# Rebuilding the stretch ahead of the first K product: conditioning softmax, norm of batch 0, adaptive-norm columns, place of V

**Profiler page.** The page is one execution under the profiler, slowest core; times in us unless marked ns, Lnnn a source line. Parts: engine busy times, 40 slices in busy tenths (PEclk is TensorE's granted clock), DMA queues, the critical chain, the costliest instruction groups (busy, mean ns, idle before and its releaser), DMA issues.

```text
span 1506.4 us, 17955 instructions
## 1 busy us (share of the span) xinstructions
PE 1462.9 (97%) x6414; PEld 1182.7 (79%) x6414; DVE 842.6 (56%) x1476; ACT 619.8 (41%) x1251; POOL 872.0 (58%) x903
## 2 busy tenths in 40 slices
PE   4799999999999999999999999999999999999998
PEld 1277888887888888888888888888887888888886
DVE  5667766546464554646455464668753276642225
ACT  1046656535353443635345262534634222422121
POOL 2876978468392557838345783745667455642300
PEclk9999999999999999999999999999999999999999
DMA  8457746577653735656373575748472424151002
GB/s 323 150 148 202 247 113 214 143 242 196 203 178 126 243 112 180 202 190 204 123 231 122 170 228 165 228 136 258 120 207 100 112 80 158 50 189 46 11 0 56
DMA packets 211322, 241.33 MB, mean 160 GB/s; under 512 B 11537, under 2 KB 142673, under 8 KB 208665
## 3 DMA queue, kind: packets, MB, share of 16 engines
q1 hardware_dynamic: 174368, 173.06, 37.3%
q10 hardware_dynamic: 36864, 67.13, 13.5%
HBM read 152.00 MB, written 88.14 MB: 159 GB/s over the span
## 4 chain that ended last, share of the span: by engine, by line
PE 83%; DVE 5%; POOL 5%; ACT 3%; issue 2%; DMA 1%; ACTq 1%; SPq 0%; DVEq 0%; POOLq 0%
PE ps_m L1270 60%; PE ps_s L1270 21%; POOL probT L770 2%; DVE raw L987 1%; POOL prob L764 1%; DVE stats L1039 1%; DMA raw<-x_mid 1%; ACT prob L933 1%; PE ps_m L1278 1%; DVE prob L1161 1%; ACTq L890 1%; POOL W L678 1%; ACT ps_m L900 0%; POOL acc L735 0%; ACT xT L880 0%
## 5 line engine op out<-in xcount | busy, mean ns | idle before, releaser
L770 POOL TENSOR_TENSOR probT<-probT 128x512 fp32r<-128x512 f32 x256 | 324.8, 1300 | 306.1 <-ACT probT L953 305.5
L1270 PE MATMUL ps_m<-xT,W 128*128 128x512 f32 x1536 | 360.0, 390 | 0.4 <-DVE xT L1103 0.3
L1270 PEld LDWEIGHTS ps_m<-xT,W 128*128 128x128 f32 x1536 | 288.5, 188 | 61.3 <-DVE xT L1103 1.5
L882 ACT ACTIVATE QK<-ps_m,cols 128x512 fp32r<-128x512 f32 x128 | 88.0, 693 | 269.8 <-PE ps_m L1270 269.7
L764 POOL TENSOR_SCALAR prob<-prob,row_inv 128x512 f32<-128x512 f32 x256 | 173.7, 696 | 29.2 <-DVE row_inv L1156 28.4
L933 ACT ACTIVATE prob<-ps_s,neg_max 128x512 f32<-128x512 f32 x256 | 172.6, 688 | 41.2 <-DVE neg_max L1151 29.7
L1270 PE MATMUL ps_s<-QK 128*128 128x512 f32 x768 | 186.4, 391 | 3.0 <-DVE QK L1105 2.0
L1270 PE MATMUL ps_m<-probT,V 128*128 128x512 f32 x768 | 185.7, 390 | 1.6 <-POOL probT L770 1.6
L1161 DVE STREAM_TRANSPOSE prob<-prob 128x512 f32<-128x512 f32 x256 | 166.2, 687 | 25.6 <-POOL prob L764 24.8
L1105 DVE SCALAR_TENSOR_TENSOR QK<-ps_m,cols,QK 128x512 fp32r<-128x512 f32 x128 | 95.5, 747 | 151.5 <-ACT QK L882 151.4
L1270 PE MATMUL ps_m<-W,O 128*128 128x512 f32 x768 | 177.9, 390 | 1.7 <-DVE acc L1147 1.7
(11 more groups left out here) (145 smaller groups left out, 1373.4 us busy)
## 6 DMA issues: line engine op xcount, KB each, us to landing
p_mid<-prob SPq DMA_DIRECT2D x256, 256.0 KB, 5.6
probT<-p_mid ACTq DMA_DIRECT2D x256, 256.0 KB, 4.1
xT<-xT_mid SPq DMA_DIRECT2D x48, 512.0 KB, 7.1
raw<-in_L_cond_qkv_w SPq DMA_DIRECT2D x12, 1024.0 KB, 7.2
xT_mid<-xT SPq DMA_DIRECT2D x4, 2048.0 KB, 9.3
raw_w<-in_L_cond_ffn_w SPq DMA_DIRECT2D x8, 1024.0 KB, 8.1
raw<-in_L_cond_ffn_w SPq DMA_DIRECT2D x7, 1024.0 KB, 9.9
acc<-in_x SPq DMA_DIRECT2D x4, 1024.0 KB, 8.6
```

The lines of the kernel that those rows point to most:

```text
L770: nc.gpsimd.tensor_tensor(low, f(low), f(probT[:, HI, j, :]), ALU.subtract).then_inc(c_lo, 1)
L882: nc.scalar.activation(dst, bank, ACT.Identity, bias=bias).then_inc(hi_done, 1)
L1270: last = mm(out_ap, stationary(a, k), moving(c, k), start=(k == 0 and n == 0), stop=(k == last_k - 1 and n == len(PAIRS) - 1))
```

**Timings so far.**

| | before |
|---|---|
| median of 3 runs | 1508.78 us (1508.68 to 1510.34) |
| profiled execution, its own time | 1508.12 us |
| its span in the profile | 1506.4 us |
| TensorE busy | 1462.9 us (97%) |
| VectorE, ScalarE, GpSimd busy | 842.6, 619.8, 872.0 us |
| mean granted TensorE clock | 0.995 of full speed |

**Computes.**

```python
# L0: x is (4, 512, 512); eight block sums of 64 tokens, pooled by a softmax
block_repr = inputs.reshape(B, n_blocks, block_size, H).sum(axis=2)
keys = jnp.einsum('bnh,kh->bnk', block_repr, Wk)
keys = keys / sqrt(mean(keys * keys) + EPS) * rms_weight
attn = jax.nn.softmax(jnp.einsum('bnh,h->bn', keys, q), axis=-1)
attended = jnp.einsum('bn,bnh->bh', attn, block_repr)
x0 = inputs + (attended @ Wo.T)[:, None, :]
x = inputs + _ln(x0) * ln_gamma + ln_beta
# L1: 16 heads of 128, hidden width 2048
ada = (timestep_embed @ ada_w + ada_b)[:, None, :]
shift1, scale1, gate1, shift2, scale2, gate2 = jnp.split(ada, 6, axis=-1)
qkv = (_ln(x) * (1.0 + scale1) + shift1) @ qkv_w + qkv_b
attn_out = softmax(q @ k.T * DH ** -0.5) @ v     # per head
x = x + gate1 * (attn_out @ out_w + out_b)
x = x + gate2 * (gelu((_ln(x) * (1.0 + scale2) + shift2) @ ffn_w1 + ffn_b1) @ ffn_w2 + ffn_b2)
```

**Change tried.**

- Token sums: two adds per batch on VectorE in place of one strided reduce. The block sums come out of TensorE already as columns (`block_sums`).
- Softmax: the scores are broadcast to all partitions by one product, and the weighted sum is taken over columns on VectorE. One product then gives the projection of batch 0 in all partitions; a second gives the rows for the other batches.
- Norm of batch 0: x and beta are summed into PSUM ahead of time by products with the identity and a row of ones; VectorE centres and multiplies by gamma, ScalarE scales by the inverse deviation, TensorE adds the result into PSUM (`add_scaled`). The second norm reads PSUM; ScalarE normalises three tiles, VectorE one. The inverse deviations are taken in halves of two tiles.
- Conditioning in columns: `ada_chunk` takes 128x128 pieces of the weight as the stationary operand and the four columns of the conditioning as the moving one, 16 products per chunk. Chunks 0, 1, 3 and 4 stand behind the projection; chunks 2 and 5 (the gates) behind the first K and Q.
- First K and Q are interleaved by part, as X tiles come. ScalarE makes the high part of the first K and Q weights, GpSimd the low part. V of batch 0 moves one head later (V0 with head 1, V1 with head 2, V2 and V3 with head 3); its weights are split later, and those of the output product in two halves behind heads 1 and 2.
- Small loads are issued by ScalarE's queue, Wk between x of batches 1 and 2.

The diff, cut to its core (in order: tile list, loads, GpSimd, ScalarE, VectorE, TensorE):

```diff
     for n in range(HG):
         steps += [("K", n), ("Q", n)]
-        steps += v(n) + (x(0, 1) if n == HG - 1 else [])
+        steps += [[], v(0), v(1), v(2) + v(3) + x(0, 1)][n]
         steps += s(n)
...
-put_norm(1, [("V", 0, 0, 0)] * 4, ("K", 1), [("S", 1, 3)] * 2 + [("Q", 2)] * 2, [("S", 2, 3)] * 4, (0, 1, 2))
+put_norm(1, [("Q", 0)] * 4, ("S", 0, 3), [("S", 1, 3)] * 2 + [("Q", 2)] * 2, [("S", 2, 3)] * 4, (0, 1, 2))
...
             for b in range(B):
                 sp.dma_start(acc[:, tiles(b), :], rows(x, b)).then_inc(x_loaded[b], 16)
-            sp.dma_start(Wk_sb[:, :, :], Wk.rearrange("(r p) h -> p r h", p=P)).then_inc(wk_loaded, 16)
-            sp.dma_start(x4[0:32, 0, :], bcast(rms_w, 32)).then_inc(rq_loaded, 16)
-            sp.dma_start(x4[0:32, 1, :], bcast(cond[1], 32)).then_inc(rq_loaded, 16)
+                if b == 1:
+                    sp.dma_start(Wk_sb[:, :, :], Wk.rearrange("(r p) h -> p r h", p=P)).then_inc(wk_loaded, 16)
             sp.dma_start(Wo_sb[:, :, :], Wo.rearrange("(r p) h -> p r h", p=P)).then_inc(wo_loaded, 16)
-            sp.dma_start(raw[:, :, :], qkv_v[MV][0]).then_inc(raw_loaded, 16)
-            sp.dma_start(wide[:, 0, :], bcast(gamma, P)).then_inc(affine_loaded, 16)
-            sp.dma_start(wide[:, 1, :], bcast(beta, P)).then_inc(affine_loaded, 16)
-            sp.dma_start(ada[:, :], bcast(ada_b, B)).then_inc(adab_loaded, 16)
-            for c in range(2):
-                sp.dma_start(ada_buf[c], ada_v[c]).then_inc(adaw_loaded[c], 16)
-            sp.wait_ge(raw_loaded, 16)
-            sp.wait_ge(pro_blocks, 1)
-            sp.dma_start(raw2[:, :, :], qkv_v[MK][0]).then_inc(raw_loaded, 16)
-            sp.wait_ge(wT_psum, 2 * KT)
-            sp.wait_ge(pro_keys, 1)
-            for c in range(2, 6):
-                if c == 4:
-                    sp.wait_ge(raw_free, 1)
-                    sp.wait_ge(raw_loaded, 32)
-                    sp.dma_start(raw[:, :, :], qkv_v[MQ][0]).then_inc(raw_loaded, 16)
-                sp.dma_start(ada_buf[c][:, :, :], ada_v[c]).then_inc(adaw_loaded[c], 16)
+            sp.dma_start(wide[:, 0, :], bcast(gamma, P)).then_inc(gamma_loaded, 16)
+            load_first(MK, qkv_v[MK][0])
+            load_first(MQ, qkv_v[MQ][0])
+            for c in (0, 1, 3, 4):
+                load_ada(c)
...
+            load_first(MV, qkv_v[MV][0])
+            sp.wait_ge(wT_psum, 2 * KT)
+            for c in (2, 5):
+                load_ada(c)
...
-            split_pieces(MV, MV, 0, range(0, 3))
-
+            pool.wait_ge(keys_sq, 1)
+            nc.gpsimd.tensor_scalar(small[:, 1:2], small[:, 0:1], 1.0 / D, EPS, ALU.mult, ALU.add).then_inc(keys_mean, 1)
             pool.wait_ge(keys_mean, 1)
             nc.gpsimd.tensor_tensor(small[:, 3:4], small[:, 1:2], minus_half[0:32, 0:1], ALU.pow).then_inc(keys_rms, 1)
-            split_pieces(MV, MV, 0, range(3, 4))
-            split_pieces(MK, MK, 1, src=raw2)
-            split_pieces(MQ, MQ, 2, range(0, 1), scale=SCALE)
-            pool.wait_ge(affine_loaded, 32)
-            add_beta(0)
-            inverse_std(0)
-            split_pieces(MQ, MQ, 2, range(1, 4), scale=SCALE)
-            inverse_std(1)
+            first_lows(MK, range(4))
+            first_lows(MQ, range(2))
+            half_inverse_std(0)
+            first_lows(MQ, range(2, 4))
+            half_inverse_std(1)
+            half_inverse_std(2)
+            half_inverse_std(3)
             add_proj(1)
+            split_pieces(MV, MV, 2, src=raw2)
             add_beta(1)
-            split_pieces(MO, MO, 3, src=raw2)
...
+                    split_pieces(MO, MO, 3, range(2), src=raw2)
+                    inverse_std_and_shift(1)
+                if n == 2:
+                    split_pieces(MO, MO, 3, range(2, 4), src=raw2)
...
+            for mat in (MK, MQ):
+                act.wait_ge(first_loaded[mat], 16)
+                for q in range(4):
+                    at = piece(mat, q)
+                    src = at(first_raw[mat])
+                    if mat == MQ:
+                        nc.scalar.activation(src, src, ACT.Identity, scale=SCALE).then_inc(first_scaled, 1)
+                        act.wait_ge(first_scaled, q + 1)
+                    nc.scalar.copy(at(W[:, mat, HI]), src).then_inc(first_hi, 1)
             act.wait_ge(proj_psum, 1)
-            nc.scalar.copy(proj_rows, ps_m[0:B, 2, :]).then_inc(proj_sb, 1)
+            nc.scalar.copy(proj_rows, ps_m[0:B, 1, :]).then_inc(proj_sb, 1)
+            for i in range(TT):
+                act.wait_ge(z_centred, i + 1)
+                act.wait_ge(rstd_half, i // 2 + 1)
+                nc.scalar.activation(x4[:, i, :], x4[:, i, :], ACT.Identity, scale=rstd[:, i:i + 1]).then_inc(u_done, 1)
+            def first_hat(i):
+                act.wait_ge(shift_half, i // 2 + 1)
+                nc.scalar.activation(x4[:, i, :], ps_s[:, i, :], ACT.Identity, bias=shift[:, i:i + 1],
+                                     scale=rstd[:, i:i + 1]).then_inc(hat_act, 1)
+            def keep(i):
+                if i == TT - 1:
+                    act.wait_ge(x_sum, TT)
+                nc.scalar.copy(acc[:, i, :], ps_s[:, i, :]).then_inc(x_copied, 1)
+            for i in range(2):
+                first_hat(i)
+            for i in range(2):
+                keep(i)
+            first_hat(2)
...
             for b in range(B):
                 dve.wait_ge(x_loaded[b], 16)
-                v.tensor_reduce(raw2[:, b, :], acc[:, tiles(b), :].rearrange("p i d -> p d i"), axis=AX_X,
-                                op=ALU.add).then_inc(token_sums, 1)
-            dve.wait_ge(pro_blocks, 1)
-            v.tensor_copy(blocks[:, :], ps_m[0:32, 2, :]).then_inc(pro_blocks_sb, 1)
+                t = TT * b
+                if b:
+                    dve.wait_ge(token_sums, b)
+                link(v.tensor_tensor(pair_sums, acc[:, t:t + 2, :], acc[:, t + 2:t + 4, :], ALU.add))
+                v.tensor_tensor(sums[:, b, :], pair_sums[:, 0, :], pair_sums[:, 1, :], ALU.add).then_inc(token_sums, 1)
...
+            link(v.tensor_tensor(weighted[:, :, :], blocksT[:, :, :],
+                                 soft[:, 32:64].unsqueeze(1).to_broadcast([P, KT, 32]), ALU.mult))
+            link(v.tensor_reduce(att, weighted[:, :, :].rearrange("p k (b n) -> p k b n", n=NBLK), axis=AX_X, op=ALU.add))
+            link(v.reduce_sum(soft[:, 4:8], expd, axis=AX_X))
+            link(v.reciprocal(soft[:, 8:12], soft[:, 4:8]))
+            v.tensor_scalar(att_bc, att[:, :, 0:1].to_broadcast([P, KT, P]), soft[:, 8:9], None,
+                            ALU.mult).then_inc(att_ready, 1)
...
+            dve.wait_ge(proj_bc, 1)
+            for i in range(TT):
+                if i:
+                    dve.wait_ge(z_centred, i)
+                link(v.tensor_tensor(pro_z, acc[:, i, :], ps_m[:, 3, :], ALU.add))
+                half_moments(pro_z, i)
+                if i == 0:
+                    dve.wait_ge(gamma_loaded, 16)
+                if i % 2:
+                    dve.wait_ge(var_half, i // 2 + 1)
+                v.scalar_tensor_tensor(out=x4[:, i, :], in0=pro_z, scalar=mean_var[:, i, 0:1], in1=wide[:, 0, :],
+                                       op0=ALU.subtract, op1=ALU.mult).then_inc(z_centred, 1)
+            for i in range(TT):
+                dve.wait_ge(x_sum, i + 1)
+                half_moments(ps_s[:, i, :], i)
+                if i == 1:
+                    dve.wait_ge(ada_psum, 4)
+                    for half in range(2):
+                        ada_columns(half)
+            dve.wait_ge(rstd_half, 4)
+            v.tensor_scalar(x4[:, 3, :], ps_s[:, 3, :], mean_var[:, 3, 0:1], rstd[:, 3:4], ALU.subtract,
+                            ALU.mult).then_inc(hat_dve, 1)
...
+            def block_sums(b):
+                pe.wait_ge(token_sums, b + 1)
+                for k in range(KT):
+                    at = 128 + 32 * k + NBLK * b
+                    last = mm(pro[:, at:at + NBLK], sums[:, b, P * k:P * k + P], block_ind[:, :], start=True, stop=True)
+                return last
+            pe.wait_ge(x_loaded[0], 16)
+            pe.wait_ge(beta_row_loaded, 16)
+            for i in range(TT):
+                mm(ps_s[:, i, :], ident[:, :], acc[:, i, :], start=True, stop=False)
+                mm(ps_s[:, i, :], ones[0:1, :], beta_row[:, :], start=False, stop=False)
+            block_sums(0)
+            block_sums(1)
+            turn_weight(0)
+            block_sums(2)
+            block_sums(3).then_inc(pro_blocksT, 1)
...
+            pe.wait_ge(att_ready, 1)
             pe.wait_ge(wT_sb, 2 * KT)
             for k in range(KT):
-                last = mm(ps_m[0:B, 2, :], att_sb[:, B * k:B * k + B], WoT[:, k, :], start=(k == 0), stop=(k == KT - 1))
+                last = mm(ps_m[:, 3, :], att_bc[:, k, :], WoT[:, k, :], start=(k == 0), stop=(k == KT - 1))
+            last.then_inc(proj_bc, 1)
+            pe.wait_ge(att_ready, 2)
+            for k in range(KT):
```

(230 more changed lines are left out.)

229 lines of the change are left out of this document (97 added, 132 removed).

**After the run.** Slower: a run takes 1.5% more time than it did.

| | before | after |
|---|---|---|
| median | 1508.73 us (4 runs) | 1530.86 us (4 runs, 1529.42 to 1532.48) |
| ratio to before | | 1.0147, 95% interval 1.013 to 1.0165 |
| span of the profiled execution | 1506.4 us | 1527.7 us |
| TensorE busy | 1462.9 us | 1500.0 us |
| mean granted TensorE clock | 0.995 | 0.983 |

The kernel became slower by 22.1 us. The profile's page of the kernel after shows where in the span to look; each digit is the granted clock in a fortieth of it, in tenths.

What follows compares the result with a forecast made beforehand. A serial chain ahead of the first K was taken as the bound, TensorE behind it: 14 us gained, 7.8 lost to gates, 2 or 3 back, summed as 8 to 10 gained; 1499 us, range 1487 to 1514.

Steps and rivals of the forecast that it cites:

- Token sums by two adds, done near 20 us: Ahead of the first K: two adds replace the 3.7 us reduce per batch, leaving the x loads as limit, near 20 us.
- Broadcast projection near 36 us: Ahead of the first K: with shorter token sums and softmax, the projection is broadcast near 36 instead of 47.7 us.
- A conditioning chunk at 3.9 us, 32 passes of 0.123: Conditioning on TensorE: each 512-column chunk is 32 passes with full weight loads, 0.123 us each, about 3.9 us at full clock.
- The later identity sums: TensorE behind the broadcast: two identity sums, entered at 1.8 us, behind three chunks, and two more behind a further chunk.
- TensorE sets the stretch between broadcast and normalised batch: Behind the broadcast: TensorE needs until 59 us, other engines finish their half norms inside that; normalised batch at 62 against 76.1.
- Two to three us of idle time back behind Q: Behind Q: less TensorE idle time gives 2 or 3 us back.
- The way to slower: Conditioning: narrow passes let the clock fall, 7.4 us a chunk, gates cost up to 15, about 1516 us; slower 0.23.
- the 14 us gained ahead of K: Ahead of the first K: the normalised batch 0 comes at 62 instead of 76.1 us, 14 gained.
- 7.8 lost: Between Q and S: the two gate chunks now stand on TensorE, costing 7.8 us.
- V one head later costs nothing: V of batch 0, one head later: moves work and saves none; no us entered.

**Why the prediction was wrong.**

It forecast 1499 us from 1508.8, faster; the kernel took 1530.9 against 1508.7, slower by 1.47% (1.3 to 1.65%).

The main cause of the slowdown is the conditioning in columns. Its 192 passes in six chunks, each with a full 128x128 weight load and four moving columns, stand on TensorE's path with 33.1 us (16.36 and 6.83 ahead of the first K, 3.63 and 6.28 between Q and S), where before the wide products ran beside VectorE's norm. While they run, the granted clock falls from 1.00 to 0.50. Repeating the four columns to 128, more work in the same passes, held the clock and took the kernel to 1515.0 us, 17.1 of the 22.1 us; taking a quarter of the passes, which leaves three quarters of the sum out, took it to 1503.9. The second cause is the sum of x and beta into PSUM ahead of the block sums: leaving it out took the kernel to 1520.1 us, 12.0 us less (9.2 by its trace). With the columns repeated and the early sums left out the kernel took 1503.9 us, 6.0 less than the kernel before, but its output lacks x and beta of batch 0.

The forecast missed by 31.9 us. The broadcast came 15.2 us later than estimated, the stretch from there to the normalised batch took 11.0 more, the gate chunks 2.1 more, and the first scores 2.2 more than at the full clock: together 30.5.

- **Token sums by two adds, done near 20 us: right.** VectorE ended the last at 19.8. The reason given, that the loads of x would be the limit, was not what set it: the eight adds ran one right behind the other from 11.7 us on.
- **Broadcast projection near 36 us: this step failed most.** It ended at 51.2. The estimate took the loads as the only limit of the block sums and had no term for the 16 passes of x and beta that TensorE does first. They took 1.00 us each, 16 us, and VectorE, done at 19.8, waited 14.46 us for the block columns. With them left out the broadcast ended at 41.95 us: of the 15.2 us of error they explain 9.2; 3.9 of the rest lie in the products for the keys and the projection, 5.92 and 5.20 us there, where four such products took 3.60 at the full clock.
- **A conditioning chunk at 3.9 us, 32 passes of 0.123: this step failed too.** It assumed the full clock. There a chunk took 3.63 us, a little under the estimate. But on average the first three took 5.5, the fourth 6.83, and one of the gates 6.28: 33.1 us for six, where 23.5 had been entered. The later identity sums, entered at 1.8 for two, took 3.6 for the same reason.
- **TensorE sets the stretch between broadcast and normalised batch: right.** From the broadcast to the last tile it took 37.0 us, against 28.4 of VectorE's chain before; 26 were forecast.
- **Two to three us of idle time back behind Q: borne out, and lost again.** From the first scores to the K of the fifth head TensorE stood idle for 2.9 us before and 0.1 after. But the half clock reached into the first scores, 5.25 us, where 3.01 was had with the columns repeated.
- **The way to slower was named, and priced too low.** The falling clock was given 1516 us; it came, with 0.21 us a pass (6.83 / 32), and the missing term of the early sums came on top. The forecast's own figures make more of it: at 7.4 us a chunk all of the 14 us gained ahead of K are lost, the gates cost 15, and 2 or 3 come back, about 1521 us. With the early sums left out, so that the falling clock stands alone, the kernel took 1520.1. The forecast is also a little beyond its own terms: 14 gained, 7.8 lost and 2 or 3 back make 8 to 9 us, and 1499 is 9.8 below the time before.
- **V one head later costs nothing: borne out.** The first scores began 18.9 us later with a V of 2.9 us still to come, and the first K of the fifth head 20.8 us later: the distance did not grow.

The Trainium skill, in "TensorE: Matmul & The Clock Gate", Part 1, has the clock at one of two levels, set by how busy TensorE has been. The two levels agree with this trace (0.50 and 1.00); the busy time in the profile does not tell which one: it was 5.00 of 5.00 us from 60 to 65 us, at 0.50.

**What to carry to other kernels.**

Where a small product is turned round so that its few columns move and its weights are loaded, price it at the half clock, for itself and for what comes right behind it, unless a trace shows as long a run of such passes at the full one; repeating the moving columns into unused PSUM cost next to nothing here (0.114 us a pass against 0.113) and gave back 17.1 us. Work that is moved onto the engine that will bound the kernel must be entered in the sum of every stretch in which that engine comes first in order, even if it looks like filling: products that need no result yet still stand ahead of those that are waited for. And when a stretch of another engine is shortened, look at what TensorE did beside it for nothing before.

**What was not expected of the hardware.**

The early sums went at 1.00 us a pass of 512 columns, from 9.7 to 25.7 us without a pause, while the profile gives a granted clock of 1.00 for that stretch:

```profile
14.00:20.00 6.00, 6.00 (x7) 1.49 (x7) 5.50 (x6) 0.00 (x0) 0.00 (x0) 1.00 1.02 395
```

The later identity sums are passes of the same shape. They took 0.94 us each (3.76 / 4) at a recorded clock of 0.50, and 0.47 (1.88 / 4) at 1.00 in the kernel with the columns repeated. So the early passes went at about the pace of the half clock. The first clock below 1.00 is shown only from 34.6 us, so it may be that the column holds no record of the first microseconds; what held those passes is not settled. It matters for the price: at 0.47 a pass the early sums would be 7.5 us instead of 16.

The kernel before shows the slow pace too. Its block sums, also passes of 512 columns, took 0.96 us each up to 24.2 us, so this price could have been read ahead of the run:

```profile
18.66 1.92 PE L1197 MATMUL ps_m<-raw,block_ind 128*32 128x512 f32 x2 [1.72 <-DVE raw L987]
```

The plainest reading is this: the same 32 passes take 3.63 and then 6.28 us within one stretch, and with 32 times the columns the second take 3.73. A pass with more to stream can be the faster one.
